# Value projection moved beside the edge softmax, edge scores in column groups, and the last residual by transpose

## The diff under test

The value projection leaves `edges` and becomes `values`, run around the end of the edge loop and the softmax; ScalarE copies each tile out twice (rounded and whole), and GpSimd subtracts the two. Projections read `X` itself instead of a copy. The scores of four steps are computed as one group, with a weight of 32 columns for each step, into four column groups of one bank, which then holds all scores in the softmax's layout. The log-adjacency row is made within the edge loop instead of ahead of the second norm. In `rows` the residual enters its bank as a transpose of `X`, to which the output product adds. The loops of layer 3 are unrolled fully. TensorE gets products without a reader (`keep_warm`) at the start, after the aggregation, after the second dense layer and after the LSTM.

```diff
@@ pool @@
-            copies("ln3", "xqv", "xs_e")
-            pool.wait_ge(s["xqv"], T)
+            made(pool.memset(ring[:, 14, 0:256], 0.0))
+            for g in range(4):
+                for b in range(PAIR):
+                    c = HEADS * (PAIR * g + b)
+                    pool.tensor_copy(abz[:, g, b, c:c + HEADS], abd[:, :]).then_inc(s["abz"], 1)
...
-            copies("ln3", "o_pe", "xs_o")
+            for t in range(T):
+                pool.wait_ge(s["xv_r"], t + 1)
+                pool.tensor_tensor(vv_lo[:, cols(t, W)], vv_raw[:, cols(t, W)], vv_hi[:, cols(t, W)].bitcast(F32),
+                                   ALU.subtract).then_inc(s["xv_l"], 1)
@@ dve, edges @@
-                    dve.wait_ge(s["xv_c"], t + 1)
-                    dve.tensor_tensor(vv_lo[:, cols(t, W)], bank[2 + u][:, :], vv_hi[:, cols(t, W)].bitcast(F32),
-                                      ALU.subtract).then_inc(s["xv_l"], 1)
...
-                    dve.wait_ge(s["e_done"], t2 + 1)
-                    dve.tensor_copy(ET[:, :, cols(t2, PAIR * HEADS)],
-                                    bank[6 + u2][:, 0:EB * PAIR * HEADS].rearrange("p (e c) -> p e c", e=EB))\
-                        .then_inc(s["e_c"], 1)
...
-            dve.wait_ge(s["tr_e"], 1)
+            dve.wait_ge(s["e_done"], T // 4)
             dve.wait_ge(s["pool_c"], same_steps)
-            link(dve.tensor_tensor(sm[:, 0, :], bank[0][:, 0:E], larow[:, :], ALU.add))
+            link(dve.tensor_tensor(sm[:, 0, :], bank[6][:, 0:E], larow[:, :], ALU.add))
@@ act @@
+            def values(t):
+                act.wait_ge(s["xv_pe"], t + 1)
+                x = bank[V_BANKS[t % 4]]
+                act.activation(vv_hi[:, cols(t, W)], x[:, :], ACT.Copy).then_inc(s["xv_c"], 1)
+                act.activation(vv_raw[:, cols(t, W)], x[:, :], ACT.Copy).then_inc(s["xv_r"], 1)
+            for t in range(T):
+                edges(t)
+            values(0)
+            edges(T)
+            for t in range(1, T):
+                values(t)
+                if t == 6:
+                    act.wait_ge(s["sm_e"], 1)
+                    act.activation(sm[:, 2, :], sm[:, 1, :], ACT.Exp).then_inc(s["exd"], 1)
@@ pe @@
+            def keep_warm(o, count):
+                for _ in range(count):
+                    mm(o.rearrange("p (m n) -> p m n", m=NB), ones[:, :], adjs[:, :, :])
...
+            keep_warm(bank[5][:, :], 3)
             pe.wait_ge(s["in_w2"], 48)
...
+            keep_warm(bank[6][:, :], 4)
             pe.wait_ge(s["o_stored"], T)
             norm("1")
...
-            pe.wait_ge(s["dch"], at["ladiag"])
-            for e in range(EB):
-                ins = mm(bank[7][:, e * P:(e + 1) * P], ones[:, :], dgs[:, e, :])
-            ins.then_inc(s["setup_pe"], 1)
+            keep_warm(bank[6][:, :], 3)
+            keep_warm(bank[6][:, :], 2)
             norm("2")
@@ pe, edges @@
-                    pe.wait_ge(s["xs_e"], t + 1)
...
-                        mm(bank[u][:, q * P:(q + 1) * P], xs_r(u)[:, q * P:(q + 1) * P], wlin[:, :])
-                    for q in range(4):
-                        ins = mm(bank[2 + u][:, q * P:(q + 1) * P], xs_r(u)[:, q * P:(q + 1) * P], wval[:, :])
+                        ins = mm(bank[u][:, q * P:(q + 1) * P], X[:, t * W + q * P:t * W + (q + 1) * P], wlin[:, :])
                     ins.then_inc(s["xqv"], 1)
...
-                    for e in range(EB):
-                        for b in range(PAIR):
-                            c = (e * PAIR + b) * HEADS
-                            ins = mm(bank[6 + u2][:, c:c + HEADS],
-                                     ring[:, 14 + u2, b * E + e * P:b * E + (e + 1) * P], abd[:, :])
...
+                if t % 4 == 1 and t > 4:
+                    score(t // 4 - 1)
+
+            def score(g):
+                if g == 0:
+                    pe.wait_ge(s["abz"], 4 * PAIR)
+                pe.wait_ge(s["lr"], 4 * g + 4)
+                for b in range(PAIR):
+                    for i in range(4):
+                        ins = mm(bank[6][32 * i:32 * i + 32, 0:E], abz[:, g, b, :],
+                                 lrs[:, (4 * g + i) % 8, b * E:(b + 1) * E],
+                                 g == 0 and b == 0, g == T // 4 - 1 and b == PAIR - 1)
+                ins.then_inc(s["e_done"], 1)
+
+            def values(t):
+                if t < 2:
+                    pe.wait_ge(s["xq_c"], T - 1 + t)
+                    pe.wait_ge(s["xq_l"], T - 1 + t)
+                if t >= 4:
+                    pe.wait_ge(s["xv_r"], t - 3)
+                for q in range(4):
+                    ins = mm(bank[V_BANKS[t % 4]][:, q * P:(q + 1) * P], X[:, t * W + q * P:t * W + (q + 1) * P], wval[:, :])
+                ins.then_inc(s["xv_pe"], 1)
+            for t in range(T):
+                edges(t)
+            values(0)
+            edges(T)
+            values(1)
+            values(2)
+            score(T // 4 - 1)
+            for t in range(3, T - 1):
+                values(t)
+            pe.wait_ge(s["att"], 1)
             for e in range(EB):
-                ins = pe.transpose(bank[0][:, e * P:(e + 1) * P], ET[:, e, :], ident[:, :])
-            ins.then_inc(s["tr_e"], 1)
-            pe.wait_ge(s["sm_e"], 1)
+                ins = pe.transpose(bank[6][:, e * P:(e + 1) * P], sm[:, 3, e * P:(e + 1) * P], ident[:, :])
+            ins.then_inc(s["tr_a"], 1)
+            values(T - 1)
@@ pe, rows @@
+                    else:
+                        pe.wait_ge(s["xv_r"], T - 3 + t)
+                    pe.wait_ge(s["xv_l"], t + 1)
...
-                        mm(bank[4 + u3][:, q * P:(q + 1) * P], xs_r(u3 % 2)[:, q * P:(q + 1) * P], ident[:, :], True, False)
+                        pe.matmul(bank[4 + u3][:, q * P:(q + 1) * P], X[:, t3 * W + q * P:t3 * W + (q + 1) * P], ident[:, :],
+                                  start=True, stop=False, is_transpose=True)
...
-            over(pe, T, 3, rows, 8, unroll=4)
+            for t in range(T + 3):
+                rows(t, t % 4, t // 4)
```

More of the change, by code:

```diff
@@ L148, in build_program @@
         same = ring[:, 2:5, :].rearrange("p a (b e) -> p (a b) e", b=2)
-        ET = aht[:, 0, :].rearrange("p (e c) -> p e c", e=EB)
         AT = aht[:, 1, :].rearrange("p (e c) -> p e c", e=EB)
@@ L179, in build_program @@
                                        ("spl", [P, 2, 4, 512], F32R), ("pts", [P, 8, 512], F32))
-        vv_hi, vv_lo, e_hi, e_lo = stage(("vv_hi", [P, TOK], F32R), ("vv_lo", [P, TOK], F32R),
-                                         ("e_hi", [P, 4, 512], F32R), ("e_lo", [P, 4, 512], F32R))
+        vv_hi, vv_lo, e_hi, e_lo, lrs = stage(("vv_hi", [P, TOK], F32R), ("vv_lo", [P, TOK], F32R),
+                                              ("e_hi", [P, 4, 512], F32R), ("e_lo", [P, 4, 512], F32R),
+                                              ("lrs", [P, 8, 512], F32))
+        _, vv_raw = stage(("vv_pad", [P, TOK], F32), ("vv_raw", [P, TOK], F32))
         names = ["in_adj", "in_w1", "in_w2", "in_x", "in_w", "in_wl", "w_h", "w_l", "in_e", "in_a", "pool_c", "setup_pe", "dch", "ach", "xa0", "xa1",
@@ L194, in build_program @@
                   "max_on", "mx", "ex", "tp", "tp_a", "tp_d", "al_on", "al", "av", "rc", "rc_b", "rc_t", "rc_c", "av_c"]
-        names += ["xs_e", "xqv", "xq_c", "xv_c", "xq_l", "xv_l", "z_done", "z_c", "lr", "e_done", "e_c",
-                  "tr_e", "sm_e", "exd", "att", "tr_a", "at_c",
-                  "xs_o", "vt", "vt_c", "vt_h", "vt_l", "yt", "yt_c", "o_pe", "bs", "nm", "aggr_on", "st3", "lgo", "rso", "o_fin", "out0", "out1"]
+        names += ["xqv", "xq_c", "xv_pe", "xv_c", "xv_r", "xq_l", "xv_l", "z_done", "z_c", "lr", "e_done", "abz",
+                  "sm_e", "exd", "att", "tr_a", "at_c",
+                  "vt", "vt_c", "vt_h", "vt_l", "yt", "yt_c", "o_pe", "bs", "nm", "aggr_on", "st3", "lgo", "rso", "o_fin", "out0", "out1"]
         s = {n: sem(n) for n in names}
         block = ctx.enter_context(nc.Block())
+        abz = ring[:, 14, 0:256].rearrange("p (g b c) -> p g b c", g=4, b=PAIR)
         sm = ring[:, 0:2, :].rearrange("p a (b e) -> p (a b) e", b=2)
@@ L227, in build_program @@
         Q_AT, K_AT, V_AT, V_COPY_AT = 1, 2, 6, 7
+        V_BANKS = (0, 1, 4, 5)
         S_LAG, EXP_LAG, TURN_LAG, RC_LAG, AV_LAG, RC_COPY_LAG, OUT_LAG = 4, 5, 7, 6, 9, 10, 11
@@ L503, in _ @@
             over(pool, T, 3, attend, 4)
-            copies("ln3", "xqv", "xs_e")
-            pool.wait_ge(s["xqv"], T)
+            pool.wait_ge(s["ln3"], T)
+            pool.wait_ge(s["in_a"], 16 * HEADS)
+            made(pool.memset(ring[:, 14, 0:256], 0.0))
[3 more added lines that the diff above has]
+                    pool.tensor_copy(abz[:, g, b, c:c + HEADS], abd[:, :]).then_inc(s["abz"], 1)
             for j in range(2):
@@ L726, in _ @@
                 lstm(k)
-            dve.wait_ge(s["ach"], 4)
-            for e in range(EB):
```

(121 more changed lines are left out.)

## The program it belongs to

```python
def _L3_gnn_ref(H, W_lin, W_val, a, W_out, A0, src, dst):
    Xq = (H @ W_lin.T).reshape(bt, n, h, dh)
    Xv = (H @ W_val.T).reshape(bt, n, h, dh)
    Qs = Xq[:, src]
    Kt = Xq[:, dst]
    e = jnp.einsum('behd,hd->beh', jax.nn.leaky_relu(Qs + Kt, LRELU_SLOPE), a)
    e = e + jnp.log(A0[src, dst] + EPS)[None, :, None]
    e_t = e.transpose(1, 0, 2)
    m = jax.ops.segment_max(e_t, src, num_segments=n)
    ex = jnp.exp(e_t - m[src])
    denom = jax.ops.segment_sum(ex, src, num_segments=n)
    attn = ex / denom[src]
    Vt = Xv[:, dst].transpose(1, 0, 2, 3)
    Y = jax.ops.segment_sum(attn[..., None] * Vt, src, num_segments=n)
    Y = Y.transpose(1, 0, 2, 3).reshape(bt, n, d)
    return Y @ W_out.T
```

## The kernel as it stood

| | |
|---|---|
| median of 3 runs (lowest, highest) | 919.87 us (917.03, 920.99) |
| the profiled execution: its time, its span | 917.32 us, 915.5 us |
| TensorE busy | 825.4 us (90%) |
| VectorE busy | 670.2 us (73%) |
| ScalarE busy | 633.3 us (69%) |
| GpSimd busy | 175.2 us (19%) |
| TensorE's granted clock, mean of the span | 0.971 |
| TensorE busy and granted clock, 780 to 830 us (edge loop) | 50.0 of 50 us, 1.00 |
| TensorE busy and granted clock, 840 to 850 us (softmax) | 7.43 of 10 us, 0.67 |
| TensorE busy and granted clock, 860 to 900 us (output loop) | 40.0 of 40 us, 1.00 |

### Profiler output for the unedited kernel

One profiled execution on the slowest core, in us unless ns is written; L12 is line 12 of the kernel. 1 busy time (PEld: TensorE's weight loads), 2 busy tenths in 40 slices (PEclk: granted clock), 3 DMA queues, 4 the chain that ended last, 5 costly groups with the idle time before them and its releaser, 6 DMA issues.

```text
span 915.5 us, 17225 instructions
## 1 busy us (share of the span) xinstructions
PE 825.4 (90%) x4880; PEld 635.1 (69%) x4880; DVE 670.2 (73%) x1663; ACT 633.3 (69%) x1454; POOL 175.2 (19%) x242
## 2 busy tenths in 40 slices
PE   5998798988999899999992969999999988997996
PEld 4664235987778789997782326666666643997995
DVE  5338786777698978877669948888888866556674
ACT  2555686555798877877562859999999978442576
POOL 1000001110000201000018134455544410112110
PEclk9998999999999999999996989999999999998999
DMA  3252001000000000000000036566555500000022
GB/s 104 71 177 91 0 0 47 1 0 0 24 1 1 23 1 1 1 1 0 1 1 0 0 87 136 127 138 138 121 120 120 122 1 0 1 0 1 24 76 87
DMA packets 37793, 42.20 MB, mean 46 GB/s; under 512 B 5360, under 2 KB 23920, under 8 KB 37232
## 3 DMA queue, kind: packets, MB, share of 16 engines
q1 hardware_dynamic: 36320, 41.17, 17.9%
q10 hardware_dynamic: 1296, 0.42, 0.3%
q0 software_dynamic: 128, 0.00, 0.0%
HBM read 12.21 MB, written 4.19 MB: 18 GB/s over the span
## 4 chain that ended last, share of the span: by engine, by line
PE 55%; ACT 17%; DVE 16%; issue 10%; SPq 1%; ACTq 1%; DMA 1%; DVEq 0%
PE bank L1121 54%; ACT ring L1029 8%; DVE ring L679 2%; ACT hl_hi L966 2%; DVE ring L754 2%; DVE ring L714 1%; DVE hl_lo L724 1%; ACT y_hi L986 1%; DVE hl_hi L722 1%; ACT spl L1062 1%; ACT att_out L1045 1%; SPq L390 1%; PE bank L1347 1%; DVE ring L702 1%; ACT ring L947 1%
## 5 line engine op out<-in xcount | busy, mean ns | idle before, releaser
L1009 ACT ACTIVATE ring<-bank,bl 128x512 f32<-128x512 f32 (+1 forms) x252 | 153.9, 654 | 56.3 <-PE bank L1121 55.6
L1029 ACT ACTIVATE ring<-ring,den 128x256 f32<-128x256 f32 x256 | 127.4, 502 | 15.5 <-DVE den L754 15.3
L754 DVE CUSTOM_DVE_ANT_0 ring<-bank,mbias 128x256 f32<-128x256 f32 x256 | 96.4, 420 | 27.9 <-PE bank L1121 27.8
L1121 PE MATMUL bank<-hl_hi,w_hi 128*128 128x512 f32 (+1 forms) x252 | 93.1, 369 | 3.8 <-DVE hl_lo L724 3.8
L440 POOL COPY ring<-X 128x512 f32 (+1 forms) x48 | 31.5, 658 | 322.0 <-PE bank L1121 196.6
L1121 PE MATMUL bank<-hl_lo,w_hi 128*128 128x512 f32 (+1 forms) x252 | 92.8, 368 | 0.0
L1121 PE MATMUL bank<-hl_hi,w_lo 128*128 128x512 f32 (+1 forms) x252 | 92.7, 368 | 0.0
L1347 PE MATMUL bank<-ident,ring 128*128 128x128 f32 x512 | 78.2, 275 | 4.6 <-DVE pts L772 1.8
L489 POOL CAST stk<-spl 32x1024 fp32r<-32x1024 f32 x64 | 66.1, 1033 | 80.0 <-DVE spl L790 70.1
L1121 PE MATMUL bank<-stk 128*128 128x256 f32 x256 | 71.4, 361 | 8.5 <-DVE den L754 6.3
L1121 PEld LDWEIGHTS bank<-stk 128*128 128x128 f32 x256 | 40.5, 189 | 38.0 <-DVE den L754 21.3
(11 more groups left out here) (213 smaller groups left out, 2133.8 us busy)
## 6 DMA issues: line engine op xcount, KB each, us to landing
stk<-spl SPq DMA_DIRECT2D x192, 128.0 KB, 2.4
ring<-in_x_tok SPq DMA_DIRECT2D x32, 128.0 KB, 2.2
X<-in_x_feat SPq DMA_DIRECT2D x4, 1024.0 KB, 9.0
out_x<-ring SPq DMA_DIRECT2D x32, 128.0 KB, 1.8
ring<-in_wih_t SPq DMA_DIRECT2D x4, 256.0 KB, 2.7
ring<-in_whh_t SPq DMA_DIRECT2D x4, 256.0 KB, 3.0
adjs<-in_adj SPq DMA_DIRECT2D x1, 256.0 KB, 2.8
adjt<-in_adj_t SPq DMA_DIRECT2D x1, 256.0 KB, 3.2
```

The lines of the kernel that those rows point to most:

```text
L754: ins = dve.tensor_tensor_reduce(pr(j0)[:, h * N:(h + 1) * N], bank[3 + j0 % 2][:, h * N:(h + 1) * N], mbias[:, r, h, :], -1.0, -NEG, ALU. ...
L1009: act.activation(ring[:, 2 * gate + u, 0:width], bank[2 * gate + u][:, 0:width], ACT.Tanh if gate == 2 else ACT.Sigmoid, bias=bl[:, p - 1, ...
L1029: ins = act.activation(pr(j0)[:, h * N:(h + 1) * N], pr(j0)[:, h * N:(h + 1) * N], ACT.Exp, scale=-1.0, bias=den[:, j0, h:h + 1], accum_ou ...
L1121: return pe.matmul(o, l, r, start=first, stop=last)
```

## Forecast, written ahead of the run

The prediction took TensorE to bound the edge and output loops; 8 to 17 us from an earlier output loop, 5 within it and 2 to 3 from the clock were summed as 15 to 25 off 919.87: 901 us, range 890 to 911.

## On the chip

New time over old: 0.9676, so faster.

| | before | after |
|---|---|---|
| median (lowest to highest) | 919.39 us (917.03 to 920.99) | 889.78 us (888.76 to 890.29) |
| ratio, 95% interval | | 0.9676 [0.9658, 0.9694] |
| the profiled execution: time, span | 917.32 us, 915.5 us | 889.68 us, 887.9 us |

(The median of before is now of four runs; of the three that the prediction knew it was 919.87.)

The account below looks back on a forecast made before the run.

Parts of the forecast that it names:

- the price of the output loop: Output loop of layer 3: 28 instructions a step instead of 32, about 47 us instead of 53, counted as 5 us.
- TensorE bounds the edge loop and the output loop: Layer 3: TensorE holds the chain for 57.72 us in the edge loop and 53.44 us in the output loop.
- The edge loop no longer waits 2 us for a copy: Before the edge loop: it starts 2 us earlier, as 2.21 us are no longer spent waiting for a copy.
- The new scores take 14.9 us in series or 3.7 us at once: Edge loop: 64 wider score products take 14.9 us one after the other, 3.7 us if four column groups run at once.
- the output loop begins 8 to 17 us sooner: Start of the output loop: 8 us sooner with scores in series, 17 us with scores at once.
- ScalarE copies each value tile twice, 1.2 us a tile, 20 us in all: Value tiles: two copies take 1.2 us for what took 0.59, about 20 us; the output loop waits for nearly all.
- Keeping the clock up before the norms gives 2 to 3 us: Gaps before the norms: keeping TensorE's clock up there may give 2 to 3 us.
- On the other side: Scans and output loop: unrolled code, doubled ScalarE copies and GpSimd's subtractions slow them, ending at 925 us; slower 0.03.

## Looking back

### Why the prediction was wrong in size

The forecast was 901 us, 890 to 911; the kernel took 889.78. Direction and mechanism held, the size did not. The step that failed is the price of the output loop: 5 us were counted for it and 8.45 measured.

The main cause of the outcome is that TensorE, which sets the end in layer 3, has less work in its loops there and less idle time between them. From the end of the third norm to the end of the kernel 140.8 us became 116.0, which is 24.8 of the 27.6 us between the two traces. Three parts of the change carry it. With the value projection put ahead of the softmax alone that stretch took 9.8 us longer (the whole kernel 8.7), with the scores at full weight width alone 8.6 (7.9), with the identity product alone 6.6 (5.4): 25.0 in all. That this comes so near to 24.8 is in part chance: the parts were not tried together, and the edge loop's first products, which no longer wait 2.2 us for the norm's end, come on top. The loops' unrolling was not tried by itself, but TensorE was busy without a break in the loops before as well (50.0 of 50 us, 40.0 of 40). The other 2.9 us were won ahead of layer 3.

Point by point:

- *TensorE bounds the edge loop and the output loop.* Right. An edge step was 3.6 us for 32 instructions and is 1.83 us for the 16 that stayed; an output step was 3.68 us and is 3.20 with four instructions less.
- *The edge loop no longer waits 2 us for a copy.* The time was there, the reason was another: in the kernel before, the copies for the first two steps had been made some 20 us earlier, and the loop started at 776.95 us, right behind the third norm's last write at 776.85. The changed kernel's first projections start 2.3 us ahead of that write's end.
- *The new scores take 14.9 us in series or 3.7 us at once; which, I can't tell, so the output loop begins 8 to 17 us sooner.* The two prices were right: 4 x 3.62 = 14.5 us with full-width weights, 4.3 us in column groups. It began 16.3 us sooner within layer 3, near the upper end. Leaving the matter open and taking the middle cost about 4 us of the forecast. The Trainium skill, "TensorEngine Tiling (Array Packing)", Key Properties, says that tiles work independently and can run matmuls in parallel. The trace agrees, with 3.62 against 1.07 us for the same 16 instructions.
- *ScalarE copies each value tile twice, 1.2 us a tile, 20 us in all.* Mis-sized. Two copies that follow each other start 0.48 us apart, though each is recorded with 0.60 us and more, so a tile costs 0.97 us and all sixteen about 15.5. Nor did they alone set the output loop's start: the chain of waits runs through VectorE's softmax, and with GpSimd's subtractions moved out of the softmax, where the copies were what remained, the first sum followed the softmax's first addition only 1.6 us sooner. The mean of a group is the length of one record, not the distance between two.
- *The output loop wins 6 us, of which I counted 5 because ScalarE and VectorE would be nearly full.* This step failed. From the loop's first sum by source node to the end 8.45 us were won. The discount had no ground: ScalarE is busy 9.1 of 10 us there and still sets nothing. With the identity product put back alone a step took 3.67 us instead of 3.20 and the stretch 65.6 us instead of 59.05: the transpose brought 6.5 us, and a step lost the full price of four instructions. The kernel before took 67.5 us for the stretch, 2 us more than that, and the sum had put nothing down for these. About 1.6 of them lie in the loop's first two steps, where the granted clock of before was 0.93 as a mean of 850 to 860 us and that of the run with the identity product 1.00; that the clock is the reason was not tried by itself.
- *Keeping the clock up before the norms gives 2 to 3 us.* The kernel is 2.9 us ahead there, but without the products that have no reader it took 890.75 us, 1.0 us more, with an interval that overlaps. The size fits, the cause I named accounts for about 1 us of it, and not clear of the noise; the rest stays open.
- *On the other side: GpSimd's subtractions slow the scans.* That happened. The softmax grew from 6.9 to 12.6 us. These 5.7 us lie on the chain, but they did not turn the sum against the 24.2 us that were won up to the softmax's first addition. With the subtractions moved behind the softmax the scans were back at 0.70 us and the time stayed (888.74 against 888.87 us), since ScalarE's copies then hold the exponential (VectorE waits 3.08 us for it) and the subtractions slow the output loop instead.

The terms by the traces, 16.3 + 8.45 + 2.9, give 27.6 us, above the 15 to 25 I wrote down; 2 us more lie in the profiled execution of before, which was faster than its median. With the output loop at its 8.45 us the sum would have reached 28.5 at its upper end. The forecast of 901 came from that term and from taking the middle of the scores' two cases.

### What to carry to other kernels

Where one engine sets the end on both sides of a serial chain, move work of that engine from the loop into the chain's gap: the work leaves the loop's price, and the engine's clock stays up for what follows. A narrow product that fills only some weight columns is worth regrouping so that several sit in different column groups. Before cutting a gain because other engines are nearly full, look whether anything on the bound engine waits for them at all; 9 of 10 us busy was not a bound here.

### What the runs showed of the hardware

- VectorE slows down beside GpSimd when it reads two tiles from SBUF. With GpSimd subtracting SBUF tiles at 1.47 us each, the first two scans of 256 elements took 2.30 us together instead of 1.42, the later ones 1.61 and 1.64 instead of 0.69, and the products 1.31 (the last one 0.75) instead of 0.42, while the addition with one input in PSUM stayed at 0.42 us and the reciprocal with one input at 1.75 us. With the subtractions moved away the scans and products were back at 0.70 and 0.42 us. The Trainium skill, "SBUF — State Buffer", Who interferes with whom, says that a VectorE instruction with two SBUF inputs contends with a GpSimd instruction that reads SBUF, and one with a single SBUF input outside VectorE's two-port modes does not; the trace agrees in both halves.
- Score products of 32 weight columns in four column groups took 1.07 us for 16 instructions, the same at 128 weight columns 3.62 us: a factor of 3.4, in float32.
- A float32 transpose of 128 x 128 is one instruction where the identity product is two, and the product that follows can add to its bank. With four such transposes among 28 instructions a step the granted clock stayed at 1.00, the higher level (2.4 GHz).
- With TensorE idle through most of the softmax (busy 1.58 of 10 us), in the run with the value projection ahead of it, the granted clock was 0.65 as a mean of the 10 us in which it began again, between the levels of 1.2 and 2.4 GHz, and its first 16 products took 3.43 us; with the value products in the gap it stayed at 1.00.
